# Row scores one head at a time in row groups, and layer 0's input also loaded by columns and normalised there by GpSimd

## The diff under test

The row scores of a chunk are no longer four matmuls of 128x512 against a block-diagonal matrix, but sixteen of 32x128 against the keys of one head, each in the row group of its head; a bank now holds one head for all four tiles, and the block-diagonal matrix and the ScalarE copies that filled it are gone. In layer 0, for groups 1 to 7, x is loaded a second time, by columns from a transposed copy in memory, into the buffer of the first load once its statistics are taken. The two numbers per token of the layer norm are stored to memory and loaded back to all partitions as rows, GpSimd multiplies and adds them in eight operations, and ScalarE and VectorE take the high and the low part from that buffer. For these groups ScalarE's normalisation and TensorE's transposes are gone. VectorE computes the shift earlier in the step, and v_sb lies elsewhere in the on-chip memory.

```diff
         xT_hi, xT_lo = sb("xT_hi", [P, KC, SUP], f32r), sb("xT_lo", [P, KC, SUP], f32r)
         xa = sb("xa", [P, NSUB, D], fp32)
-        k_row = sb("k_row", [P, KC, HPC * KEYS], f32r)
+        v_sb = sb("v_sb", [KEYS, 2, B, D], fp32)
         kT_hi = sb("kT_hi", [P, 2, B, KC, KEYS], f32r)
         kT_lo = sb("kT_lo", [P, 2, B, KC, KEYS], f32r)
 
...
             return s % NSUP // NSUP_B
 
+        def by_columns(s):
+
+            return 0 < s < NSUP
+
+        def turn(s):
+
+            return s if s == 0 else s - NSUP + 1
+
         def ahead(e, u, steps, more):
...
 
+            def column_load(s):
+                sp.wait_ge(x_stats, NSUB * (s + 1))
+                for k in range(KC):
+                    load(xa[:, k, :], xcols[k * P:(k + 1) * P, s * SUP:(s + 1) * SUP], xcol_load[k])
+
+            def rows_out(s):
+                sp.wait_ge(x_shift, s + 1)
+                load(rows_dram[0, :, :], rstd[:, :], xr_store)
+                load(rows_dram[1, :, :], shift[:, :], xr_store)
+
+            def rows_back(s):
+                sp.wait_ge(xr_store, 32 * s)
+                load(x_rows[:, :, :].rearrange("q c t -> q (c t)"),
+                     rows_dram.rearrange("c p j -> (c p j)").unsqueeze(0).to_broadcast([P, 2 * SUP]), xr_load)
+
             def bias_rows(s, j):
...
@@ -411,8 +437,11 @@
             for i in range(-2, NS - 1):
                 F, X, O, TT = i + 1, i + 2, i - 1, i - 2
                 if X > 1 and real(X):
+                    if by_columns(X - 1):
+                        sp.wait_ge(xT_lo_done, NSUB * X)
                     for j in range(NSUB):
-                        sp.wait_ge(xT_done, NSUB * (X - 1) + j + 1)
+                        if not by_columns(X - 1):
+                            sp.wait_ge(xT_done, NSUB * turn(X - 1) + j + 1)
                         load_x(X, j, xa, xa_load)
                 if 0 < X < NSUP:
                     sp.wait_ge(seg_clamped, X)
...
@@ -437,15 +466,23 @@
                     sp.wait_ge(v_done, 2 * B)
                     for j in range(NSUB):
                         load_x(0, j, xb, xb_load)
+                if by_columns(X):
+                    column_load(X)
+                    if not real(TT):
+                        rows_out(X)
                 if real(TT):
                     bias_rows(O, NSUB - 1)
                     for j in range(NSUB):
                         n = NSUB * TT + j
+                        if j == 2 and by_columns(X):
+                            rows_out(X)
                         if layer(TT) == 0:
                             sp.wait_ge(x2_done, n + 1)
                             load(x2_tiles[n, :, :], xs0[:, j, 0:D], x2_store[j])
                         else:
                             plain_rows(TT, j)
+                if by_columns(X):
+                    rows_back(X)
                 if real(O):
                     for j in range(NSUB - 1):
                         bias_rows(O + 1, j)
...
@@ -471,6 +508,7 @@
             for j in range(NSUB):
                 plain_rows(LAST - 1, j)
             sp.wait_ge(st_done, HPC * KC * NS)
+            sp.wait_ge(pv_done, KC * NS)
             for u in range(NU):
                 w2_load(0, u)
...
                 pool.wait_ge(f_deq, NSUB * s + j + 1)
                 g_.tensor_tensor(xs0[:, j, 0:D], xs0[:, j, 0:D], xn[:, j, :], ALU.add).then_inc(x2_done, 1)
+
+            def x_columns(s):
+                def tokens(k):
+                    return xa[:, k, :].rearrange("q (j p) -> q j p", j=NSUB)
+
+                def row(c):
+                    return x_rows[:, c, :].rearrange("q (p j) -> q j p", j=NSUB)
+
+                pool.wait_ge(xr_load, 16 * s)
+                for k in range(KC):
+                    pool.wait_ge(xcol_load[k], 16 * s)
+                    g_.tensor_tensor(tokens(k), tokens(k), row(0), ALU.mult).then_inc(x_scaled, 1)
+                for k in range(KC):
+                    pool.wait_ge(x_scaled, KC * (s - 1) + k + 1)
+                    g_.tensor_tensor(tokens(k), tokens(k), row(1), ALU.add).then_inc(x_moved, 1)
 
...
                 if real(TT) and layer(TT) == 1:
                     scatter_rows(TT)
-                if 0 <= X < NSUP and X > 0:
+                if by_columns(X):
+                    x_columns(X)
...
                 else:
                     a.activation(kT_hi[:, L, :, m, :], src, ACT.Identity, bias=bk_sb[:, m:m + 1]).then_inc(k_hi_done, 1)
 
-            def k_rows(s):
-
-                wait(act, r_done, NSUB * KC * s)
-                act.wait_ge(consts_ready, 5)
-                act.wait_ge(k_hi_done, KC * (layer(s) + 1))
-                for g in range(HPC):
-                    a.activation(k_row[head(g), :, cols128(g)], kT_hi[head(g), layer(s), batch(s), :, :].bitcast(fp32),
-                                 ACT.Copy).then_inc(krow_done, 1)
-
             def exps(s, m):
                 for g in range(HPC):
...
 
             def x_high(s, j):
-                act.wait_ge(xT_done, NSUB * s + j + 1)
+                if by_columns(s):
+                    act.wait_ge(x_moved, KC * (s - 1) + j + 1)
+                    wait(act, q_done, KC * s)
+                    a.activation(xT_hi[:, j, :], xa[:, j, :], ACT.Copy).then_inc(xT_hi_done, 1)
+                    return
+                act.wait_ge(xT_done, NSUB * turn(s) + j + 1)
                 wait(act, q_done, KC * s)
                 a.activation(xT_hi[:, :, cols128(j)],
                              st_bank[X_BANK[j]][:, :].rearrange("p (k t) -> p k t", k=KC),
...
                         tail_norm(TT, 2)
                         tail_norm(TT, 3)
-                    if F in (0, NSUP_B, NSUP, NSUP + NSUP_B):
-                        k_rows(F)
...
                     if fr:
                         q_high(F, 2)
-                    if xx:
+                    if xx and not by_columns(X):
                         for j in range(NSUB):
                             x_norm(X, j)
...
             def x_shifts(s):
                 dve.wait_ge(x_rstd, s + 1)
+                if by_columns(s - 1):
+                    dve.wait_ge(xr_store, 32 * (s - 1))
                 v.scalar_tensor_tensor(shift[:, :], mean_var[:, :, 0], -1.0, rstd[:, :],
                                        ALU.mult, ALU.mult).then_inc(x_shift, 1)
...
                 v.tensor_scalar(rq[:, k, :], xn[:, 0, :], MAGIC, MAGIC, ALU.add, ALU.subtract).then_inc(rhs_done, 1)
 
             def row_max(s, m):
-                for j in range(NSUB):
-                    n = NSUB * (KC * s + m) + j + 1
-                    dve.wait_ge(r_done, n)
-                    if m == 0 and j == 0:
+                for g in range(HPC):
+                    dve.wait_ge(r_done, HPC * (KC * s + m) + g + 1)
+                    if m == 0 and g == 0:
+                        dve.wait_ge(consts_ready, 5)
                         wait(dve, m_done, s)
-                    v.tensor_reduce(negm[:, j, :, m], r_bank(m, j)[:, :].rearrange("p (g k) -> p g k", g=HPC),
+                    v.tensor_reduce(negm[:, :, g, m], r_bank(m, g)[:, :].rearrange("p (j k) -> p j k", j=NSUB),
                                     AX.X, ALU.max, negate=True).then_inc(max_done, 1)
 
             def key_sets():
...
             def x_low(s, j):
                 dve.wait_ge(xT_hi_done, NSUB * s + j + 1)
+                if by_columns(s):
+                    v.tensor_tensor(xT_lo[:, j, :], xa[:, j, :], xT_hi[:, j, :].bitcast(fp32),
+                                    ALU.subtract).then_inc(xT_lo_done, 1)
+                    return
                 v.tensor_tensor(xT_lo[:, :, cols128(j)],
                                 st_bank[X_BANK[j]][:, :].rearrange("p (k t) -> p k t", k=KC),
...
                         for m in range(KC):
                             c_scale(O, m)
+                    if by_columns(X):
+                        x_shifts(X)
                     if i == 0:
                         k_low(1, 1)
...
                         for m in range(KC):
                             c_low(O, m)
-                    if xx:
+                    if xx and not by_columns(X):
                         x_shifts(X)
...
             def row_scores(s, m):
 
+                L, b = layer(s), batch(s)
+                pe.wait_ge(k_hi_done, KC * L + m + 1)
+                if L == 0 and m == 0:
+                    pe.wait_ge(sets_ready, 1)
+                    pe.wait_ge(sets_done, s + 1)
                 pe.wait_ge(q_hi_done, KC * s + m + 1)
-                if m == 0:
-                    pe.wait_ge(krow_done, HPC * (s // NSUP_B + 1))
-                    if layer(s) == 0:
-                        pe.wait_ge(sets_ready, 1)
-                        pe.wait_ge(sets_done, s + 1)
                 for j in range(NSUB):
-                    if m < KC - 1:
-                        if real(s - 1):
-                            pe.wait_ge(exp_done, HPC * (KC * (s - 1) + m + 1) + j + 1)
-                        if m:
```

(62 more changed lines are left out.)

## The program it belongs to

```python
def _L0_xattn_ref(q, kv_src, seg_id, Wq, Wkv, Wo):          # 16 heads of 32; kv_src: 128 rows
    qh, (kh, vh) = heads(q @ Wq.T), heads(kv_src @ Wkv.T)
    gather = seg_id[:, :, None] - arange(4)                  # each token sees 4 keys
    scores = where(gather < 0, min, qh . kh[clip(gather, 0, lkv - 1)] * SCALE)
    return (softmax(scores) @ vh[clip(gather, 0, lkv - 1)]) @ Wo.T
x = x + _L0_xattn_ref(_layernorm(x), ctx_1024, itok, ...)
x = x + int8_product(_layernorm(x), L0_ffn_rhs)              # rows and columns quantised to int8
x = x + attention(_layernorm(x), ctx_1024, ctx_1024, ...)    # layer 1: all 128 keys, with biases
x = x + switch_ffn(_layernorm(x), ...)                       # 8 experts, capacity 256, 2048 hidden
```

## Where the time went without the edit

| what | value |
|---|---|
| time, median of 3 runs | 1281.51 us (1278.86 to 1282.84) |
| the profiled execution's own time, its span | 1276.43 us, 1274.7 us |
| TensorE matmuls busy | 1168.7 us, 92% of the span |
| VectorE, ScalarE, GpSimd busy | 906.3, 691.0, 297.2 us |
| stretch 262 to 322 us (layer 0, 60 us) | TensorE 59.46, VectorE 47.97, ScalarE 38.01, GpSimd 21.65 us |
| stretch 480 to 900 us (layer 1's attention, 420 us) | TensorE 358.65, VectorE 319.46, ScalarE 214.19, GpSimd 113.11 us |
| row scores, 256 matmuls of 128x512 | mean 413 ns each, overlapped |
| transposes of x, 256 matmuls of 128x128 | mean 273 ns each, overlapped |

### Its profile

The page is one execution under the profiler, slowest core; times in us unless marked ns, Lnnn a source line. Parts: engine busy times, 40 slices in busy tenths (PEclk is TensorE's granted clock), DMA queues, the critical chain, the costliest instruction groups (busy, mean ns, idle before and its releaser), DMA issues.

```text
span 1274.7 us, 21162 instructions
## 1 busy us (share of the span) xinstructions
PE 1168.7 (92%) x7704; PEld 853.2 (67%) x7704; DVE 906.3 (71%) x1548; ACT 691.0 (54%) x1053; POOL 297.2 (23%) x330
## 2 busy tenths in 40 slices
PE   6898999999999999899899998861999999999996
PEld 4554656556556566466576666541899999999995
DVE  6557987697797798888788877564566666665662
ACT  3353476575575765654654652532555556465561
POOL 6321242433420211421331321333010110110110
PEclk9899999999999999999999999975899999999998
DMA  8213134253242332233252232266738647745810
GB/s 273 78 35 108 40 111 147 70 159 105 79 144 95 104 109 75 84 93 111 66 158 100 73 97 78 60 223 218 239 107 299 226 145 271 271 154 217 305 38 17
DMA packets 84852, 171.49 MB, mean 135 GB/s; under 512 B 9219, under 2 KB 9859, under 8 KB 82720
## 3 DMA queue, kind: packets, MB, share of 16 engines
q1 hardware_dynamic: 80928, 162.20, 39.4%
q0 software_dynamic: 3840, 8.18, 1.7%
HBM read 140.64 MB, written 34.18 MB: 137 GB/s over the span
## 4 chain that ended last, share of the span: by engine, by line
PE 63%; DVE 21%; DMA 5%; issue 5%; POOL 2%; ACT 2%; SPq 1%; DVEq 0%; POOLq 0%; ACTq 0%
PE bank L297 16%; PE bank L299 15%; PE bank L298 15%; DVE negm L1113 7%; PE bank L1651 3%; PE bank L1608 2%; PE bank L1681 2%; DVE c_full L1177 2%; PE bank L1685 2%; DVE inv L1169 2%; DMA inv_scratch<-inv 1%; PE bank L1549 1%; DMA c_full<-inv_scratch 1%; DMA slots_scratch<-xs,slot 1%; DVE xs L1200 1%
## 5 line engine op out<-in xcount | busy, mean ns | idle before, releaser
L704 ACT ACTIVATE probs<-bank 128x512 f32<-128x512 f32 x256 | 131.9, 602 | 90.0 <-PE bank L1658 90.0
L1113 DVE TENSOR_REDUCE negm<-bank 128x4 f32<-128x512 f32 x256 | 158.4, 681 | 0.4 <-PE bank L1614 0.4
L297 PE MATMUL bank<-tT_hi,w_hi 128*128 128x256 f32 x512 | 146.1, 285 | 2.0 <-DVE tT_lo L1472 2.0
L298 PE MATMUL bank<-tT_lo,w_hi 128*128 128x256 f32 x512 | 146.1, 285 | 0.0
L299 PE MATMUL bank<-tT_hi,w_lo 128*128 128x256 f32 x512 | 146.0, 285 | 0.0
L297 PE MATMUL bank<-xT_hi,wq_hi 128*128 128x512 f32 x256 | 109.1, 426 | 6.7 <-DVE qT_lo L1156 3.1
L1466 DVE TENSOR_TENSOR w_lo<-w_raw,w_hi 128x2048 fp32r<-128x2048 f32 x32 | 73.3, 2290 | 55.3 <-ACT w_hi L961 55.3
L961 ACT ACTIVATE w_hi<-w_raw 128x2048 fp32r<-128x2048 f32 x32 | 61.2, 1913 | 87.2 <-PE bank L299 84.2
L297 PEld LDWEIGHTS bank<-tT_hi,w_hi 128*128 128x128 f32 x512 | 99.3, 194 | 3.5 <-issue 2.4
L298 PE MATMUL bank<-xT_lo,wq_hi 128*128 128x512 f32 x256 | 101.2, 395 | 0.0
L299 PE MATMUL bank<-xT_hi,wq_lo 128*128 128x512 f32 x256 | 101.0, 395 | 0.0
(11 more groups left out here) (241 smaller groups left out, 2679.3 us busy)
## 6 DMA issues: line engine op xcount, KB each, us to landing
w_raw<-in_w SPq DMA_DIRECT2D x64, 1024.0 KB, 11.0
c_full<-inv_scratch SPq DMA_DIRECT2D x60, 256.0 KB, 4.4
xa<-in_x SPq DMA_DIRECT2D x32, 256.0 KB, 4.2
xb<-in_x SPq DMA_DIRECT2D x32, 256.0 KB, 2.7
x_scratch<-xs SPq DMA_DIRECT2D x32, 256.0 KB, 2.6
xa<-x_scratch SPq DMA_DIRECT2D x32, 256.0 KB, 4.1
xb<-x_scratch SPq DMA_DIRECT2D x32, 256.0 KB, 3.0
out<-xn SPq DMA_DIRECT2D x28, 256.0 KB, 2.9
```

The lines of the kernel that those rows point to most:

```text
L297: nc.tensor.matmul(out, a_hi, b_hi, start=start, stop=False)
L298: nc.tensor.matmul(out, a_hi, b_lo, start=False, stop=False)
L704: a.activation(probs[:, g, :], st_bank[g][:, :], ACT.Exp).then_inc(exp_done, 1)
L1113: v.tensor_reduce(negm[:, j, :, m], r_bank(m, j)[:, :].rearrange("p (g k) -> p g k", g=HPC), AX.X, ALU.max, negate=True).then_inc(max_done, 1)
```

## On the chip

Run time went up by 3.6%.

The changed kernel takes 1327.5 us (median of 4 runs, 1326.57 to 1331.76), the kernel before 1282.17 us beside it: a ratio of 1.036, with a 95% interval of 1.0331 to 1.0388. It is 45 us slower; the forecast was 1291 us and no more than 1312 us.

What follows compares the result with a forecast made beforehand. The prediction took TensorE to bound layer 0 and summed 1281.5 + 25 (TensorE waiting in five steps) - 15 (gains in layer 0's other steps and layer 1) = 1291 us, range 1258 to 1312 us.

Steps and rivals of the forecast that it cites:

- the tail's root behind GpSimd's new work: On GpSimd, root_tail after residuals, eight column passes and token sets: its former 7.35 us idle becomes a TensorE wait.
- the price of this delay: TensorE's last weighted sum, waiting for the row maxima: 5 us for each of five steps, +25 us in all.
- the gain outside them: Outside the five steps: 7 us in the rest of layer 0 and 8 us in layer 1, subtracted as 15 us.
- The delay of the root itself: On GpSimd, the tail's root ends near 260.6 us instead of 254.4 us, about 6 us later.
- The trip of the rows back: Loading the layer-norm rows back from memory before GpSimd's passes: landing about 4.4 us, as for c_full.
- won back upstream: In each of the five steps, 1 us regained upstream against the root's delay of about 6 us.
- a gain of 7 us: The first two steps and the last of layer 0 together win about 7 us.
- The premise that TensorE's work bounds layer 0: TensorE, busy 59.46 of 60 us from 262 to 322 us, was taken to bound layer 0.
- the strongest way to the other side: Rows and columns early enough or GpSimd's delay absorbed; TensorE saves 12 plus 20 us: 1250 us; faster had chance 0.27.
- my own price: Row scores of one chunk on TensorE: 0.43 us by heads instead of 0.91 us, 0.48 us less.
- I expected 8 us: In layer 1, where TensorE has idle time, row scores win about 8 of 15 us.
- four row groups run together: Row-score matmuls on TensorE: if four groups run together, a wave costs one 128-column transpose, 0.11 us.

## Looking back

### Why the direction was right and the size wrong

**The main cause, as forecast, is the tail's root behind GpSimd's new work.** In a step of layer 0 GpSimd now runs eight passes (12.1 us) and the token sets (8.3 us) ahead of the small root of the tail's layer norm. The token sets stood there before too, and GpSimd then waited 7.35 us for the tail's statistics. VectorE must have that root before its last row maxima, and TensorE needs those maxima for its last weighted sum. Five steps of the loop have both a group loaded by columns and a tail ahead; in four of them TensorE waits 9.0 to 10.9 us there. With only the order changed, the root ahead of the token sets, the kernel took 1293.8 us instead of 1327.5 us. With the four additions left out it took 1300.9 us.

**The step that failed was the price of this delay: I summed 5 us for each of five steps, and it is 9.1 us.** The second was the gain outside them: I summed 15 us, and the traces have a loss of 4.6 us there. So the forecast's +25 - 15 became +45.6 and +4.6, and the two terms share the miss almost evenly. The five steps (i = 1 to 5, each from one of ScalarE's copies of the transposed maxima to the next), split where VectorE computes the tail's shift, show the terms of the first:

| us, i = 1 to 5 | before | after | more |
|---|---|---|---|
| from the step's start to the shift | 49.2, 44.2, 47.4, 44.5, 44.2 | 58.4, 52.8, 53.9, 50.9, 51.5 | 38.0 |
| from the shift to the step's end | 4.9 each | 5.4, 6.4, 6.8, 6.8, 6.8 | 7.6 |

- The delay of the root itself, forecast as 6.2 us, is 6.5 to 8.6 us in the last four steps. A pass takes 1.52 us in place of the 1.28 us that I took from the residual add. The cause is the layout of the rows: with the rows read in the order of memory a pass takes 1.29 us and the kernel 1315.3 us, 12 us less. The Trainium skill lists this under "GPSIMD Engine Reference", section "Performance pitfalls for Q7 kernels": reads with a byte step above 8 cost about half as much again. Here the step is 16 bytes and a pass costs 18 to 20% more, so the direction agrees and the measured size is smaller. The trip of the rows back, taken as 4.4 us, measured 3.9 us.
- TensorE's clock was not in the sum. During the wait the granted clock falls from 2.4 to 1.2 GHz (0.50 from 286 to 290 us), and the work behind the wait starts at it: 1.93 us for eight matmuls that take 1.06 us elsewhere. From the shift to the end of the step that is 1.5 to 1.9 us in four steps. The Trainium skill says the same in "TensorE: Matmul & The Clock Gate", section "What's actually happening": the array runs at half rate unless recent activity has released the throttle. The trace agrees: 0.50 through the wait, 0.89 on the average from 294 to 300 us, when TensorE is at work again.
- I took 1 us per step as won back upstream. In four of the five steps the tail's statistics are ready 0.3 to 1.3 us earlier, but this cannot bring the root forward: GpSimd's chain hangs on the residual adds and the memory trip.

**One step of the five lost for another reason.** In step i = 1 TensorE does not wait at the last weighted sum; VectorE itself is late. There VectorE quantises the second matrix, and now works beside GpSimd's passes. Its difference of two tiles in on-chip memory takes 2.0 us instead of 0.69 us, the one that reads an accumulator bank 0.69 us in both. This difference and the quantisation, the same instructions as before, take 10.5 us more together, and the step takes 9.6 us more. Lines of VectorE in that stretch, before and after:

```profile
L1156 DVE TENSOR_TENSOR qT_lo<-bank,qT_hi 128x512 fp32r<-128x512 f32 x4 | 2.8, 692 | 4.1 <-ACT qT_hi L710 3.9 <-DVE rscale L1094 0.2
...
L1183 DVE TENSOR_TENSOR cT_lo<-c_full,cT_hi 128x512 fp32r<-128x512 f32 x4 | 2.5, 686 | 0.0
```

```profile
L1238 DVE TENSOR_TENSOR cT_lo<-c_full,cT_hi 128x512 fp32r<-128x512 f32 x4 | 7.9, 2026 | 0.0
...
L1211 DVE TENSOR_TENSOR qT_lo<-bank,qT_hi 128x512 fp32r<-128x512 f32 x4 | 2.7, 684 | 3.1 <-ACT qT_hi L756 2.9 <-DVE rscale L1145 0.2
```

That fits what the Trainium skill states in "GPSIMD Engine Reference", section "Specifications": GpSimd shares its memory interfaces with VectorE and contends with instructions that have two inputs there. In this stretch operations with one input slow down as well: one of the quantisation takes 1.67 us beside GpSimd instead of 0.43 us. This step stays 6.5 us longer than before even with the root ahead of the token sets (60.6 against 54.1 us), and there VectorE's same instructions take 7.1 us more. Without GpSimd's passes and the rows' trips it took 53.9 us, so they are the cause; that it is the contention and not the passes' length is read from the traces and was not tried alone.

**The start, forecast as part of a gain of 7 us, lost 7.9 us.** In the first step VectorE's low parts of the new group stand ahead of the last row maxima of group 0. They wait for ScalarE, ScalarE for GpSimd, GpSimd for the rows: two trips of 5.5 and 3.6 us. TensorE waits 8.3 us for these maxima, before 1.5 us. I counted the passes only against the root, and not against the group that they serve. Without the passes and the trips the first copy came at 53.7 us, as before, so they cost these 5.5 us. The other 2.4 us, in the step behind it, do not come from them: that step took 50.2 us before, 52.6 us after, and 52.9 us without the passes. With the row scores by heads alone it took 51.8 us in the one trace, so these may bring most of it; why is open.

**The premise that TensorE's work bounds layer 0 was wrong, and with it the gains there.** TensorE is busy 96% of these steps before the change, yet with the row scores by heads alone, 5 us less of its work, the kernel took 1279.2 us, 0.3% less than before, and the five steps were no shorter. With the transposes gone as well and nothing in their place (x by columns, not normalised) it took 1280.5 us, 1.0005 of before. As the traces show it, a step is a ring: the last weighted sum, the reciprocal, two trips through memory to spread it (7.2 and 5.2 us), VectorE's scaling, some 19 us of TensorE up to the end of the output projection, the residual, the tail's root and shift, the last row maxima, and again the last weighted sum. No run shortened a part of it, so that this ring sets the length of a step is argued; that TensorE's work does not is shown. In every one of the five steps before, the next copy starts 4.9 us after the tail's shift. The transposes stood outside the ring: eight behind the last product that the residual needs, eight where TensorE would otherwise wait for these maxima. Two of these groups in the kernel before, and the weighted sum behind the second:

```profile
250.73 1.03 PE L1572 MATMUL bank<-ident,xa 128*128 128x128 f32 x8
...
255.82 1.03 PE L1572 MATMUL bank<-ident,xa 128*128 128x128 f32 x8
256.79 1.07 PE L1681 MATMUL bank<-probs,v_sb 128*32 128x512 f32 x8
```

Without the transposes TensorE waits 2.3 us there. The low clock behind that wait, in two of the five steps, hides only a small part of a gain: from a step's start to the shift the five take 228.0 us against 229.5 us before, and from the shift on 2.0 us more than before. With the row scores by heads alone, part of what they save shows up as a wait of TensorE for the low part of the queries, up to 3.9 us. So the strongest way to the other side, 1250 us with 32 us of TensorE's work saved, did not exist. (Its 20 us for the row scores do not fit my own price either: 0.48 us for each of 64 chunks is 31 us.) In layer 1, I expected 8 us, and the changed kernel gains 3.3 us after the five steps.

**What held:** the direction, the wait behind the root, and that four row groups run together (in a chunk of layer 1 the four matmuls of a wave start within 13 ns of each other). Their gain was smaller than summed, 0.34 us per chunk in layer 0 and 0.31 us in layer 1 where I took 0.48 us. Sixteen matmuls of 32x128 and the sixteen of the mask take 0.90 us where four and four took 1.24 us, and the sixteen alone in layer 1 take 0.60 us instead of 0.91 us; my estimate for the sixteen was 0.43 us.

### What to carry to other kernels

An engine at 96% can still be inside a ring that other engines close: before counting its saved work, look for the instruction that it would then wait for. Work given to an idle engine with a fixed order is priced by the next small result that another engine needs from it, so put such results ahead of long passes; here that order was worth 34 of 45 us. Where a wait of several us appears on TensorE, add what the low clock costs behind it (here 1.5 to 1.9 us), and read rows in the order in which they lie when GpSimd is on the path.

### What was not expected of the hardware

- GpSimd: a multiply or add of 128x512 in fp32 takes 1.29 us with a contiguous second operand and 1.54 us (median) with one of step 16 bytes.
- VectorE beside GpSimd's two-input passes: 2.03 us instead of 0.69 us for a difference of two tiles in on-chip memory; with one operand in an accumulator bank 0.68 us, no change. An operation of one input there took up to 1.67 us instead of 0.43 us.
- Waits of 2.3 us at the same place were followed by the low clock in two steps (1.48 and 2.01 us for the two groups of eight matmuls in one) and not in three (1.07 and 1.07 us in one). The step from the shift to the end was 6.3 us in the first case and 4.65 us in the second.
